# Expert tiles indexed by block plus expert, and router weights of the second stage applied in the additions

**Profiler page.** One profiled execution on the slowest core, in us unless ns is written; L12 is line 12 of the kernel. 1 busy time (PEld: TensorE's weight loads), 2 busy tenths in 40 slices (PEclk: granted clock), 3 DMA queues, 4 the chain that ended last, 5 costly groups with the idle time before them and its releaser, 6 DMA issues.

```text
span 844.1 us, 16346 instructions
## 1 busy us (share of the span) xinstructions
PE 764.2 (91%) x4584; PEld 657.9 (78%) x4584; DVE 651.8 (77%) x1884; ACT 581.1 (69%) x1534; POOL 450.5 (53%) x398
## 2 busy tenths in 40 slices
PE   3698999799999999999999999999999789999980
PEld 3586887687878888888888887888887678797970
DVE  6675665578898878889988989987889978756572
ACT  2365667787877888877878778788777566555650
POOL 1571605587556685575657556454454685004274
PEclk8799999999999999999999999999999999999995
DMA  9598962121000100010010000000000055356785
GB/s 305 147 348 256 286 180 76 63 32 20 1 2 13 20 14 8 1 17 10 2 14 13 2 1 2 1 2 1 7 1 1 26 207 162 110 162 207 212 246 179
DMA packets 53206, 70.90 MB, mean 84 GB/s; under 512 B 7296, under 2 KB 44928, under 8 KB 52736
## 3 DMA queue, kind: packets, MB, share of 16 engines
q1 hardware_dynamic: 41024, 47.80, 18.2%
q0 software_dynamic: 9216, 16.82, 8.1%
q10 hardware_dynamic: 2880, 5.24, 1.9%
HBM read 42.80 MB, written 27.03 MB: 83 GB/s over the span
## 4 chain that ended last, share of the span: by engine, by line
PE 62%; DVE 12%; POOL 11%; issue 7%; DMA 3%; ACT 2%; DVEq 0%; SPq 0%; POOLq 0%; ACTq 0%
PE ps L1749 51%; PE ps L1954 6%; POOL sb_ropeB L1695 2%; POOL sb_xf L1698 2%; PE ps L1807 2%; DVE sb_x L1521 1%; POOL xs L1656 1%; DMA sb_wF_raw<-ys,sb_pos 1%; POOL sb_x L1686 1%; POOL xs L1664 1%; POOL sb_wF L1706 1%; DVE sb_prob L1494 1%; PE ps L1821 1%; DVE sb_wF L1501 1%; PE ps L1915 1%
## 5 line engine op out<-in xcount | busy, mean ns | idle before, releaser
L1749 PE MATMUL ps<-sb_wF 128*128 128x512 f32 (+2 forms) x1056 | 261.2, 374 | 7.5 <-DVE sb_wF L1511 5.0
L1749 PEld LDWEIGHTS ps<-sb_wF 128*128 128x128 f32 x1056 | 172.7, 190 | 26.9 <-issue 5.5
L1042 ACT ACTIVATE sb_prob<-sb_prob,sb_nmax 128x128 f32<-128x128 f32 (+3 forms) x256 | 142.2, 559 | 39.7 <-DVE sb_nmax L1494 38.9
L1695 POOL TENSOR_TENSOR sb_ropeB<-sb_ropeB,sb_sin 128x512 f32<-128x512 f32 x80 | 111.0, 1388 | 104.1 <-ACT sb_ropeB L1023 104.0
L1749 PE MATMUL ps<-sb_wF,sb_wA 128*128 128x512 f32 x576 | 154.9, 404 | 6.0 <-ACT sb_ropeB L1023 5.2
L1706 POOL TENSOR_TENSOR sb_wF<-sb_xf,sb_wF 128x384 fp32r<-128x384 f32 (+1 forms) x75 | 82.2, 1104 | 119.3 <-ACT sb_wF L1035 119.1
L1521 DVE SCALAR_TENSOR_TENSOR sb_x<-ps,sb_rinv,sb_x 128x256 f32<-128x256 f32 x256 | 122.6, 479 | 20.4 <-PE ps L1749 9.2
L1749 PEld LDWEIGHTS ps<-sb_wF,sb_wA 128*128 128x128 f32 x576 | 102.1, 188 | 32.0 <-ACT sb_ropeB L1023 13.3
L1051 ACT ACTIVATE sb_wF<-ps 128x512 fp32r<-128x512 f32 x160 | 95.4, 596 | 42.8 <-PE ps L1954 42.0
L1501 DVE TENSOR_TENSOR sb_wF<-ps,sb_wF 128x512 fp32r<-128x512 f32 x160 | 109.3, 684 | 19.4 <-ACT sb_wF L1051 18.1
L1749 PE MATMUL ps<-sb_wA,sb_wF 128*128 128x256 f32 x768 | 115.4, 286 | 7.6 <-DVE sb_x L1521 4.9
(11 more groups left out here) (198 smaller groups left out, 1284.4 us busy)
## 6 DMA issues: line engine op xcount, KB each, us to landing
ys<-sb_wA_raw SPq DMA_DIRECT2D x124, 128.0 KB, 2.5
sb_wF_raw<-xs SPq DMA_DIRECT2D x44, 128.5 KB, 3.9
sb_wA_raw<-xs SPq DMA_DIRECT2D x44, 128.5 KB, 2.8
sb_work<-xs SPq DMA_DIRECT2D x36, 128.5 KB, 2.9
sb_wA_raw<-in_wattn ACTq DMA_DIRECT2D x18, 256.0 KB, 5.0
sb_wF_raw<-in_wgu SPq DMA_DIRECT2D x4, 768.0 KB, 10.3
sb_wF_raw<-in_wdn SPq DMA_DIRECT2D x4, 768.0 KB, 12.7
sb_wA_raw<-in_wgu SPq DMA_DIRECT2D x4, 768.0 KB, 7.2
```

Source lines behind the costliest of these rows:

```text
L1042: nc.scalar.activation(own, own, ACT.Exp, scale=-1.0, bias=nmax[:, k % 2, h:h + 1], accum_out=ssum[:, k % 2, h:h + 1]).then_inc(exp_done, 1)
L1695: nc.gpsimd.tensor_tensor(ropeB[:, slot], ropeB[:, slot], sin[:], ALU.mult).then_inc(rope_mul, 1)
L1749: return nc.tensor.matmul(out, lhsT, rhs, start=start, stop=stop)
```

**Old kernel.**

- time, median of 3: 847.01 us
- profiled execution, own time: 845.92 us
- its span: 844.1 us
- granted clock of TensorE, mean: 0.975
- busy: PE, DVE, ACT, POOL: 764.2, 651.8, 581.1, 450.5 us
- chain that ended last: PE, DVE, POOL: 62%, 12%, 11%
- PE busy in 620 to 640 us: 19.30 us
- PE busy in 640 to 660 us: 16.65 us
- PE busy in 660 to 680 us: 17.04 us
- PE busy in 680 to 700 us: 17.55 us
- PE busy in 760 to 780 us: 18.52 us
- PE busy in 780 to 800 us: 20.00 us

**Reference program.**

```python
# x: (4, 512, 256); 16 experts, F = 96, the two best experts of every token
x = x + 0.5 * ffn(layernorm(x))      # first expert stage
x = x + attention(layernorm(x))      # 16 query heads, 4 key/value heads of 128, causal, rotary
x = x + 0.5 * ffn(layernorm(x))      # second expert stage, the same weights

def ffn(x):
    probs = softmax(x @ router_w)
    w, idx = top_k(probs, 2);  w = w / sum(w)
    # every expert e: (silu(x @ gate_w[e]) * (x @ up_w[e])) @ down_w[e]
    # output: sum over the two chosen experts, weighted by w
```

**Modification.** Tile s of a pool is now the pair of a 128-row block of the sorted rows and an expert, s = block + expert, so every tile begins at a multiple of 128 rows: block = s - expert. A tile may share its block with tiles of other experts. The expert of each tile comes from one table (visits), which SyncE reads too; a pair's place in ys is its place in xs plus 128 times its expert. The rows of zeros behind xs and the table of first rows go. In the second stage the results are copied unweighted, and the two weights are applied where VectorE adds the gathered rows; the second scatter of a block follows the first at once. Places of the scatters in the last attention block are set anew.

```diff
-        self.ns = z.E - 1 + -(-(2 * self.nt * P - (z.E - 1)) // P)
+        self.nr = 2 * self.nt
+        self.ns = self.nr + z.E - 1
...
-        "dve": {0: [...], 1: [...], 2: [(0.17, 0.51, range(20, 23))]},
-        "pool": {2: [(0.29, 1, range(0, 8))], 3: [(0.02, 0.22, range(8, 15))]},
+        "dve": {0: [...], 1: [...], 2: [(0.17, 0.4, range(20, 22))]},
+        "pool": {2: [(0.29, 1, range(0, 8))], 3: [(0.02, 0.22, range(8, 12))]},
...
         def load_tile(q, s):
-            first = nc.values_load(begin[s:s + 1, q.p:q.p + 1], ...)
+            e = nc.values_load(tab[s:s + 1, q.p:q.p + 1], ...)
-            sp.dma_start(tile_at(q, at), xs[q.p][bass.ds(first, P), :]).then_inc(xg_in[at % XR], 16)
+            sp.dma_start(tile_at(q, at), xs[q.p][bass.ds(e * -P + s * P, P), :]).then_inc(xg_in[at % XR], 16)
...
-        sp.wait_ge(zero_set, 1)
-        zero_rows(0)
-        zero_rows(1)
...
         def pick(q, k):
             step(nc.vector.tensor_tensor(plane(q, 2 + k), a, b, ALU.is_equal))
+            step(nc.vector.tensor_scalar(per_token(q, "lm", k), index_of(q, k), float(P), None, ALU.mult))
...
         def places(q, part):
                 nc.vector.tensor_copy(r["to"][:, :, at:at + q.nt], r["pf"][:, :, 0:q.nt]).then_inc(to_done, 1)
-            elif part == 3:
-                for piece in range(3):
-                    tables(q, piece)
+                nc.vector.tensor_tensor(pos[:, :, q.t0:q.t0 + q.nt], r["pf"][:, :, 0:q.nt], r["lm"][:, 0:2, 0:q.nt], ALU.add)\
+                  .then_inc(pos_done, 1)
             else:
-                for k in range(2):
-                    move(q, k)
+                visits(q)
...
+        def visits(q):
+            r = ROUTE[q.p]
+            scratch, first = r["ex"][:, 3], r["ex"][:, 5]
+            link(nc.vector.tensor_scalar(r["exi"][:, 0], first, float(q.pairs - 1), None, ALU.min))
+            link(nc.vector.tensor_scalar(r["exi"][:, 1], r["exi"][:, 0], 7, None, ALU.logical_shift_right))
+            link(nc.vector.scalar_tensor_tensor(scratch, r["exi"][:, 1], slot_index(q), rising(q), ALU.subtract, ALU.add))
+            link(nc.vector.tensor_scalar(scratch, scratch, 0.0, None, ALU.is_le))
+            link(nc.vector.tensor_reduce(r["cnt"][:, 0:1], scratch, AX_X, ALU.add))
+            nc.vector.tensor_scalar(tab[:, q.p:q.p + 1], r["cnt"][:, 0:1], -1.0, None, ALU.add).then_inc(tab_done, 1)
...
         def evacuate(q, s):
+            if q.n == 1:
+                nc.vector.tensor_copy(yo(s), y_at(s)).then_inc(y_evac, 1)
+                return
             nc.vector.tensor_scalar(yo(s), y_at(s), tile_at(q, s)[:, D:D + 1], None, ALU.mult).then_inc(y_evac, 1)
...
         def experts(n):
-                if q.p == 0 and i in (3, 5, 7):
-                    tables(pools[1], (i - 3) // 2)
-                elif q.p == 0 and i in (9, 11):
-                    move(pools[1], (i - 9) // 2)
+                if q.p == 0 and i == 3:
+                    visits(pools[1])
...
         def gather_add(j):
-            nc.vector.tensor_tensor(xs_t, xs_t, gathered(j), ALU.add).then_inc(gadd_done, 1)
+            share = wgt[:, t:t + 1] if k else row_weights(q)[:, t - q.t0:t - q.t0 + 1]
+            nc.vector.scalar_tensor_tensor(xs_t, gathered(j), share, xs_t, ALU.mult, ALU.add).then_inc(gadd_done, 1)
...
-        nc.vector.memset(zeros(), 0.0).then_inc(zero_set, 1)
...
         def scatter(q, n):
-            if q.p == 3 and n > 0:
-                pool.wait_ge(y_evac, q.tiles - RESULTS_LEFT + n)
-            if n < q.nt:
-                nc.gpsimd.indirect_dma_start(out=xs[q.p][:], out_offset=place_of(q, 0, n), in_=rows_of(q)[:, n], ...)
-            if n >= SECOND:
-                t, was = n - SECOND, at - SECOND
-                pool.wait_ge(first_in[was % FR], ...)
-                nc.gpsimd.tensor_copy(rows_of(q)[:, t, D:D + 1], wgt[:, q.t0 + t:q.t0 + t + 1]).then_inc(second_set, 1)
-                pool.wait_ge(second_set, len(PART_ROWS) + was + 1)
-                nc.gpsimd.indirect_dma_start(out=xs[q.p][:], out_offset=place_of(q, 1, t), in_=rows_of(q)[:, t], ...)
+            elif q.p == 3:
+                pool.wait_ge(y_evac, q.tiles - RESULTS_LEFT + 2 * n)
+            for k in range(2):
+                nc.gpsimd.indirect_dma_start(out=xs[q.p][:], out_offset=place_of(q, k, n), in_=rows_of(q)[:, n], ...)
```

More of the change, by code:

```diff
@@ L133, in program @@
     tab = sb("tab", [P, 4], I32)
-    begin = sb("begin", [P, 4], I32)
     exponent = sb("exponent", [P, N], F32)
@@ L162, in program @@
     ps = ctx.enter_context(nc.psum_tensor("ps", [P, 8, 512], F32))
-    xs = [nc.dram_tensor(f"xs{n}", (pools[n].pairs + P, RW), F32) for n in range(2)]
+    xs = [nc.dram_tensor(f"xs{n}", (pools[n].pairs, RW), F32) for n in range(2)]
     xs += [xs[1], xs[0]]
@@ L175, in program @@
     x_in = [sem(f"x_in{b}") for b in range(B)]
-    zero_set = sem("zero_set")
-    zero_out = [sem(f"zero_out{n}") for n in range(2)]
     w_hi = sem("w_hi")
@@ L202, in program @@
     to_done = sem("to_done")
-    begin_done = sem("begin_done")
     pos_done = sem("pos_done")
@@ L482, in a0_row @@
         return xf[:].rearrange("p k s -> p (k s)")[:, t * D:(t + 1) * D]
-    def zeros():
-        return wA_flat[:, 24 * 512:24 * 512 + RW]
     ROUTE = [O, O, C, O]
@@ L661, in turn_of @@
         return out
-    SECOND = 3
     RESULTS_LEFT = 20
@@ L672, in program @@
         "act": {0: [(0, 0.4, range(0, 8))], 1: [(0.13, 0.28, range(12, 16))]},
-        "dve": {0: [(0.73, 0.74, range(0, 2)), (0.87, 0.89, range(2, 4)), (0.92, 0.98, range(4, 6))], 1: [(0.48, 0.86, range(12, 19))], 2: [(0.17, 0.51, range(20, 23))]},
-        "pool": {2: [(0.29, 1, range(0, 8))], 3: [(0.02, 0.22, range(8, 15))]},
+        "dve": {0: [(0.73, 0.74, range(0, 2)), (0.87, 0.89, range(2, 4)), (0.92, 0.98, range(4, 6))], 1: [(0.48, 0.86, range(12, 19))], 2: [(0.17, 0.4, range(20, 22))]},
+        "pool": {2: [(0.29, 1, range(0, 8))], 3: [(0.02, 0.22, range(8, 12))]},
     }
@@ L813, in rank_constants @@
             sp.dma_start(ROUTE[q.p]["cb"][:], A["cb"]).then_inc(cb_in, 16)
-        def zero_rows(n):
-            end = pools[n].pairs
-            sp.dma_start(xs[n][end:end + P, :], zeros()).then_inc(zero_out[n], 16)
         def load_tile(q, s):
@@ L821, in load_tile @@
             if s == 0:
-                sp.wait_ge(begin_done, q.p + 1)
-            first = nc.values_load(begin[s:s + 1, q.p:q.p + 1], engines=[mybir.EngineType.SP], min_val=0, max_val=q.pairs,
-                                   skip_runtime_bounds_check_because="the table holds the least of that and a place")
+                sp.wait_ge(tab_done, q.p + 1)
+            e = nc.values_load(tab[s:s + 1, q.p:q.p + 1], engines=[mybir.EngineType.SP], min_val=max(s - q.nr + 1, 0),
+                               max_val=min(s, E - 1),
+                               skip_runtime_bounds_check_because="an expert's first visit comes after its number of visits")
             if s == 0:
-                sp.wait_ge(scattered[q.p], 16 * q.nt)
-                if q.n == 0:
-                    sp.wait_ge(zero_out[q.p], 16)
+                sp.wait_ge(scattered[q.p], 16 * q.nt * (1 if q.n == 0 else 2))
             if at >= XR:
                 sp.wait_ge(y_evac, at - XR + 1)
-            sp.dma_start(tile_at(q, at), xs[q.p][bass.ds(first, P), :]).then_inc(xg_in[at % XR], 16)
+            sp.dma_start(tile_at(q, at), xs[q.p][bass.ds(e * -P + s * P, P), :]).then_inc(xg_in[at % XR], 16)
         def store_tile(q, s):
@@ L902, in load_unit @@
         def load_unit(u):
-            if u == z.UQ:
-                act.wait_ge(zero_out[0], 16)
-                act.wait_ge(zero_out[1], 16)
             act.dma_start(unit(u)[2], A["wattn"][u]).then_inc(raw_in[u], 16)
@@ L1228, in places @@
             r = ROUTE[q.p]
-            te, end, base, scratch, count, first, back = (r["ex"][:, i] for i in range(7))
+            end, count, first = (r["ex"][:, i] for i in (1, 4, 5))
             place = r["L"][:, 0:q.nt * E]
@@ L1248, in places @@
                 nc.vector.tensor_copy(r["to"][:, :, at:at + q.nt], r["pf"][:, :, 0:q.nt]).then_inc(to_done, 1)
-            elif part == 3:
-                for piece in range(3):
-                    tables(q, piece)
-            else:
-                for k in range(2):
-                    move(q, k)
-        def tables(q, piece):
+                nc.vector.tensor_tensor(pos[:, :, q.t0:q.t0 + q.nt], r["pf"][:, :, 0:q.nt], r["lm"][:, 0:2, 0:q.nt], ALU.add)\
+                  .then_inc(pos_done, 1)
+            else:
+                visits(q)
@@ L1365, in last_pool @@
                 places(q, 0)
-            elif 20 <= i < 24:
+            elif 20 <= i < 23:
                 places(q, i - 19)
@@ L1401, in gather_add @@
                 dve.wait_ge(gadd_done, j)
-            nc.vector.tensor_tensor(xs_t, xs_t, gathered(j), ALU.add).then_inc(gadd_done, 1)
+            q = pools[2] if t < pools[3].t0 else pools[3]
```

(28 more changed lines are left out.)

**Predicted.** The prediction saw gains only where short VectorE steps or GpSimd's chain hold TensorE up. Its terms, 2.6 + 2.5 + 1.5 + 0.4 = 7.0 us, were cut to 6.5 for other waits: 840.5 us, range 836.5 to 845.0.

**After the run.** The edit hardly moved the run time (-0.26%).

With the change the kernel takes 844.64 us (median of 20 runs, 842.13 to 846.92), before it 846.85 us (20 runs, 844.38 to 848.84). The ratio is 0.9974, 95% interval 0.9964 to 0.9983: 2.2 us faster, where 6.5 us were forecast. The profiled execution spans 842.5 us after 844.1 us.

A forecast was written before the change was run, and what follows sets the result against it.

The forecast's parts named there:

- VectorE's shorter routing at the end of attention: End of attention: the third pool's tables (4.0 us) and moves on VectorE shorten, taking 2.5 us from TensorE's idle time.
- the first term: Second expert stage, 759.07 to 768.26 us: shorter VectorE tables and moves give back about 2.6 us of a 3.5 us stall.
- the step that counted GpSimd at the end of attention: GpSimd's chain to 694.7 us: copies (0.19 us) and gaps (0.28 us) go, three more scatters move ahead; 1.5 us gained.
- The strongest way to a slower kernel: Second attention group: two scatters hold GpSimd 2.6 us in each of eight steps, losing 10.4 us; 850.5 us, slower 0.07.
- the likeliest case: Whole kernel: 840.5 us, 6.5 us gained after some loss to other waits; faster had a chance of 0.86.
- The term for the start: Start: VectorE loses 4.4 us of work but waits for logits; less two new multiplications, 0.4 us of gain remain.

**Why the gain was a third of the forecast.**

The forecast was 7.0 us, cut to 6.5, from four terms: 2.6 us from a stall between the tiles of the second expert stage, 2.5 us from VectorE's shorter routing at the end of attention, 1.5 us from GpSimd's shorter scatters there, and 0.4 us at the start. The change made the kernel 2.2 us faster (844.64 after 846.85 us, ratio 0.9974), and the forecast range of 836.5 to 845.0 us held the time only at its upper edge.

The main cause of the measured gain is that the stall between the tiles closed, the first term, and its mechanism and size were right. VectorE no longer does the tables and moves of the last pool for 4 us between its steps for the tiles, so the 3.5 us stall of TensorE at 759 us closes and the second stage is 2.4 us shorter up to tile 100. With those VectorE steps put back for this pool alone the kernel took 847.05 us, the time of before (ratio 1.0007, 0.999 to 1.0024); its trace has 1.9 of the 2.4 us lost in that stage, and another 1.3 us before it, in code that this edit did not touch. The main cause of the missing gain is that three more scatters stood between GpSimd's rotations at the end of attention, 3.7 us of GpSimd's time.

What failed is the step that counted GpSimd at the end of attention: 1.5 us of gain for copies and gaps that go, and nothing for the three scatters that move ahead into the group where the rotations are, though the same step names them. At the forecast's own 2.6 us for two, three are 3.9 us; measured, the stretch of GpSimd from the fifth last subtraction to the last rotation's addition is 23.74 us with 9 scatters in it and 27.47 us with 12, 3.7 us more. So 2.5 + 1.5 - 3.9 leaves 0.1 us of the forecast's 4.0 for the end of attention, and the traces show 0.5. TensorE's next projections need VectorE's and GpSimd's part of the rotary work, and GpSimd ended later: the kernel was 3.9 us ahead at 667 us, by VectorE's part, and 1.3 us behind at 688 us.

Two sizes in that stretch were off as well. The copy between two scatters went, but the gap did not: from one scatter's start to the next it was 1.48 us with the copy and is 1.30 us without, so three pairs gave 0.5 us and not 1.4. VectorE's routing became shorter by more than 2.5 us, since the two moves of the third pool had taken 5.2 us in the kernel before (659.29 to 664.46 us), where those of the last pool took 1.5. But GpSimd could follow only as far as its one wait inside the stretch, 2.7 us, and a start 0.6 us earlier.

The runs show that it is the number of scatters between the rotations. With as many as before the change in that group (13 instead of 16, most still in pairs) the kernel took 842.12 us, and the end of attention gave 4.5 us, close to the 4.0 that the forecast had for it. With one per step instead of two, and the rest after the last rotation, it took 839.41 us (ratio 0.9912), and the end of attention gave 6.7 us. With VectorE's steps for the third pool put back it took 845.77 us while the scatters were in pairs, 1.1 us more than the changed kernel, but 4.9 us more (844.33 after 839.41) once there was one per step. So VectorE's saving was real, and most of it was lost behind GpSimd.

The strongest way to a slower kernel had named this mechanism (GpSimd held for two scatters, the rotations late), at 10.4 us of loss and a chance of 7% (its 850.5 us is 850.4 by its own terms). The loss was 3.7 us, since only three scatters were new in front of the last rotation. It should have been in the likeliest case. That the time still lies in the range, 836.5 to 845.0 us, is owed to the width of the range.

The term for the start was 0.4 us. VectorE got through its tables sooner, but then waited 2.40 us for logits and has two new multiplications, and the list of places that the scatters wait for was written at 36.63 us, after 36.65 before: nothing gained, as far as that engine goes. The profiled execution was 0.9 us behind at 623 us. Some loads landed late in the first stage (one at 98.93 us took 6.20 us, the median is 4.0), but that they are the reason is not shown. Whether the change itself costs time there is open: the five kernels of the experiments have the same first stage and were 0.2 us ahead to 3.3 us behind the one trace of before at that point, and that trace is of an execution 0.9 us below the median. No run was made for it.

The weighted additions take 0.48 us where the plain ones took 0.42, and the unweighted copies 0.42 us where the multiplications took 0.48; neither stands in the way of TensorE. After tile 100, up to the last gathers and stores, 0.4 us of the gain went again.

The trace analysis page of the Trainium skill (Perfetto Trace Analysis, section "DMA Instruction — SWDGE (GPSIMD)") says that the profile's end of such a transfer is the end of writing its descriptors, not of moving the data. By this the 0.96 us of a scatter are time of GpSimd itself, which is what a schedule has to count. This case agrees: in the changed kernel the last scatter of the first stage kept GpSimd for 0.96 us and landed 4.8 us after its start, while the stretch of GpSimd grew by 1.22 us per scatter.

**What to carry to other kernels.**

When two engines feed the same waiting matmuls, work out the new length of each chain on its own and take the later one; a gain on one chain is worth no more than the room the other has. That room is the waits of the other inside the stretch (here 2.7 us of GpSimd's), not all its waits nearby (7.0 us). A change that takes waits out of a schedule and in the same breath moves work forward must be priced at the place where the work now stands: 24 scatters cost the same in total everywhere, and 5.2 us depended on how many of them stood before the last rotation. Look at where the kernel is ahead and behind along its length by lining up the same instructions of both traces; the sum at the end (-1.6 us) hid +0.9, -4.8, +4.3, -2.4 and +0.4.

**What the runs showed of the hardware.**

A short VectorE instruction can take many times its length beside GpSimd. The int32 to float32 step of the tables is 128x16 in all four pools. The view of that line in the kernel before (engine, operation, count: shortest, median and longest ns, first and last start):

```profile
L1263 DVE CAST sb_exO<-sb_exiO x3: 174/174/175, 24.1 to 763.1; 128x16 f32<-128x16 int32 x3
L1263 DVE CAST sb_exC<-sb_exiC x1: 1147/1147/1147, 653.4 to 653.4; 128x16 f32<-128x16 int32 x1
```

The slow one started at 653.41 us and ended at 654.56 us, and GpSimd's addition of 128x512 ran from 653.21 to 654.52 us. In the changed kernel the step with two inputs (1.15 us from 655.16 us) ends at 656.31 us, GpSimd's addition at 656.28 us. So each ended with the GpSimd instruction that ran beside it, and the shorter table still paid this once. The moves of the third pool paid it too: this subtraction of 128x12 took 1.83 us, and the six of the other pools (128x4 and 128x12) have a median of 0.17 us. It ended at 662.69 us, GpSimd's multiplication beside it at 662.65 us (timelines of the kernel before):

```profile
660.86 1.83 DVE L1287 TENSOR_TENSOR sb_pfC<-sb_pfC,sb_lmC 128x12 f32<-128x12 f32 x1
661.35 1.30 POOL L1695 TENSOR_TENSOR sb_ropeB<-sb_ropeB,sb_sin 128x512 f32<-128x512 f32 x1
```

The Trainium skill (SBUF — State Buffer, section "Who interferes with whom") describes an exclusive lock on a port pair that the two engines share: a VectorE instruction with two SBUF inputs contends for it with a GpSimd instruction that reads SBUF, and copies and casts can do so in a mode that uses both ports, held for the whole instruction. The first two pairs of times agree. The third ends in the same way, but its VectorE instruction started 0.49 us before the multiplication, while a scatter kept GpSimd from 660.25 to 661.32 us.

The same instructions of the first expert stage do not take the same time: six kernels that share them were between 0.0 us and 3.4 us later than the trace of before at tile 61. One profiled execution of each cannot tell an effect of 1 us there.
